# Attention row maxima by blocks of 512 queries, half a unit ahead, in straight code

## The chip, the cores and the metric

One core of a Trainium2 chip runs the whole program in one launch. The metric is device time in microseconds (us) of one execution; the runs' median is compared. PE is TensorE, DVE VectorE, ACT ScalarE, POOL GpSimd, SP the queue from which this kernel issues its DMAs.

## The reference, cut to what matters

A residual block of four stages on x of 2 x 2048 tokens and 256 features: a neural memory, a product-key memory, causal attention, the product-key memory again. Only the attention changes:

```python
Q = (x @ W_dq @ W_uq).reshape(B, S, 16, 16)      # 16 heads of 16
K, V = ...                                        # the same from W_dkv, W_uk, W_uv
scores = einsum('bqhd,bkhd->bhqk', Q, K) / sqrt(16)
attn = softmax(where(causal, scores, -inf))
out = einsum('bhqk,bkhd->bqhd', attn, V).reshape(B, S, 256) @ W_o
```

## The kernel before

`attention_units` works on 8 units; a unit is four heads of one batch row with its 2048 queries and keys. Q and K are held in three bf16 parts each, laid side by side in 96 rows, so that one matmul forms scores of float precision. Three more rows of q hold the negated maximum of each query, in three bf16 parts, and those rows of k hold ones. So the scores, formed with keys on partitions, come out with the maximum already taken off, and Exp follows at once.

A unit has 40 **steps** (qb, kt): four query blocks of 512 (qb), and for each the key tiles of 128 (kt) up to the diagonal: 4, 8, 12 and 16 steps. In a step PE forms the scores of the four heads in two pairs (L1747, with a mask matmul on the diagonal, L1751), ACT takes Exp of each pair (L1838), and one step later PE weighs the values (`weigh_values`, L1762), summing in `p_o`. After a block's last step ACT copies `p_o` out (L1828); PE transposes the copy in an **output turn** (L1733); DVE takes the reciprocal of the sums (L1874), multiplies into `ao` (L1878) and sets a gate (L1882); SP stores `ao` (L1682). There is one `ao`: the multiply waits until the stores before it have landed (L1876).

The maxima come first. A **piece** is one head, one tile of 128 queries and up to 512 keys: PE forms its scores in one bank of a ring of three (L1718, mask L1721) and DVE reduces the bank to 128 maxima (L1855). A unit has 160 pieces. When they are done, DVE reduces over the key blocks (L1860), PE transposes the maxima (L1727), ACT takes the first bf16 part (L1819), DVE the second and third (L1865, L1867, L1869), and SP copies the three rows into q (L1678): a **chain**. PE may not write a bank of the ring before the turn two back has been taken from it; all turns pass through the ring in one order, which PE and DVE share.

The order is made by `attention_plan`. In the prologue PE and DVE go through all 160 pieces of unit 0. In unit n the pieces of unit n+1 are spread over the steps in proportion to their weight, up to step 36; step 37 has the turn of the maxima, and no later step has pieces. Within a step the turns stand in three parts: between the two pairs of scores, behind them, and behind the values. The last unit has no pieces. The output turn of a block comes two steps after its end, that of a unit's last block at the unit's end.

The units run in a loop of two rounds of three units (L1637), and two units of straight code follow. SP's order in unit n is: load unit n+2 into one of three slots (12 DMAs of q and k, L1670, and one of v, L1671) once the unit before is done, store three blocks, copy the maxima rows of unit n+1, store the fourth block. The stages before and behind are held apart by barriers.

Of the kernel before, what the change touches and what calls it, by code (L numbers as in the profile page):

```python
# [9 lines left out]
P = 128  # L10
# [4 lines left out]
BLK = 512  # L15
# [5 lines left out]
ONE = 1  # L21
# [1394 lines left out]
AH, DK, DC = 16, 16, 64  # L1416
HG = 4
# [8 lines left out]
NEG = -1e30  # L1426

# [139 lines left out]
def attention_plan():  # L1567

    steps = [(qb, kt) for qb in range(QB) for kt in range(STEP * qb + STEP)]
    weight = [2 * 2 * (BLK - P * max(0, kt - STEP * qb)) + 400 for qb, kt in steps]
    pieces = [("max", h, qt, kb) for h in range(HG) for qt in range(QT) for kb in range(qt // STEP + 1)]
    cost = [min(BLK, (qt + 1) * P - kb * BLK) + 120 for _, h, qt, kb in pieces]
    until = len(steps) - 3
    share, done, k, turns = sum(cost) / sum(weight[:until]), 0.0, 0, []
    passed = 0.0
    for i in range(len(steps)):
        passed += weight[i] * share
        here = []  # L1580
        while k < len(pieces) and (done + cost[k] / 2 < passed or i == until - 1):
            here.append(pieces[k])
            done += cost[k]
            k += 1
        if i == until:
            here.append(("m",))
        turns.append(here)
    ends = [i for i, (qb, kt) in enumerate(steps) if kt == STEP * qb + STEP - 1]
    for qb, e in enumerate(ends[:-1]):
        turns[e + 2].append(("o", qb))  # L1590
    return steps, turns, ends, pieces


def attention_units(nc, sem, qk_dram, v_dram, ao_dram, ident_dram):

    steps, turns, ends, pieces = attention_plan()
    NST, RING, SLOTS = len(steps), 3, 3  # L1600
    TURNS = sum(map(len, turns)) + 1
    FIRST = len(pieces) + 1
    assert TURNS % RING == 0
    with ExitStack() as ctx:
# [3 lines left out]
        def pb(name, shape):  # L1608
# [8 lines left out]
        part_max, row_max = sb("part_max", [P, HG * QT, QB]), sb("row_max", [P, P])  # L1617
        m_rows, m_rest = sb("m_rows", [HG * QT, M_ROWS, P], BF16), sb("m_rest", [HG * QT, P])
        out_t, ao, recip = sb("out_t", [P, BLK]), sb("ao", [P, STEP, GD]), sb("recip", [P, STEP, HG])
        p_s = [pb(f"p_s{i}", [P, 2, BLK]) for i in range(2)]  # L1620
        p_o = pb("p_o", [P, BLK])
        p_ring = [pb(f"p_ring{i}", [P, BLK]) for i in range(RING)]
        names = ("ident_loaded", "made", "mask_zero", "turn_ready", "turn_taken", "row_max_ready", "m_first", "m_steps", "m_ready",
                 "m_loaded", "s_ready", "prob_ready", "pv_done", "out_done", "out_copied", "ao_steps", "ao_ready", "ao_stored",
                 "floor_set", "ones_set")
# [5 lines left out]
        def above(eng, what, value):  # L1631
            if not isinstance(value, int) or value > 0:
                eng.wait_ge(what, ONE + value)

        def units(eng, unit):

            with eng.Fori(0, NU // SLOTS) as i:  # L1637
                for slot in range(SLOTS):
                    unit(i * SLOTS + slot, slot, i)
            for n in range(NU // SLOTS * SLOTS, NU):  # L1640
                unit(n, n % SLOTS, n // SLOTS)
# [20 lines left out]
        @block.sync  # L1662
        def _(sp):
            sp.dma_start(ident[:], ident_dram).then_inc(s["ident_loaded"], 16)

            def load(n, slot):
                for r, (pq, pk) in enumerate(PAIRS):
                    for which, tile, part in ((0, q, pq), (1, k, pk)):
                        src = qk_dram[which, part, bass.ds(n * GD, GD), :].rearrange("(h d) t -> d h t", d=DK)
                        sp.dma_start(tile[slot][r * DK:(r + 1) * DK, :, :], src).then_inc(loaded[slot], 16)  # L1670
                sp.dma_start(v[slot][:].rearrange("p t h c -> p (t h c)"), v_dram[bass.ds(n, 1), :, :].rearrange("n p c -> (n p) c")).then_inc(loaded[slot], 16)  # L1671

            def rows(n, slot):

                sp.wait_ge(s["m_ready"], ONE + n + 1)
                for a in range(M_ROWS):
                    dst = q[slot][KS_ROWS + a:KS_ROWS + a + 1, :, :].rearrange("o h t -> o (h t)").rearrange("o (x p) -> o x p", p=P)
                    sp.dma_start(dst, m_rows[:, a, :]).then_inc(s["m_loaded"], 16)  # L1678

            def store(n, qb):  # L1680
                sp.wait_ge(s["ao_ready"], ONE + n * QB + qb + 1)
                sp.dma_start(ao_dram[bass.ds(n, 1), qb * BLK:(qb + 1) * BLK, :].rearrange("n (t p) c -> p (n t) c", p=P),  # L1682
                             ao[:]).then_inc(s["ao_stored"], 16)

            def unit(n, slot, it):
                static = isinstance(n, int)
                if not static or n + 2 < NU:

                    sp.wait_ge(s["pv_done"], ONE + n * NST)
                    load(n + 2, (slot + 2) % SLOTS)  # L1690
                for qb in range(QB - 1):
                    store(n, qb)
                if not static or n + 1 < NU:
                    rows(n + 1, (slot + 1) % SLOTS)
                store(n, QB - 1)

            for n in range(2):
                load(n, n)
            rows(0, 0)
            units(sp, unit)  # L1700
            sp.wait_ge(s["ao_stored"], ONE + 16 * NU * QB)

        def turn_base(n):
            return n * TURNS + FIRST

        @block.tensor
        def _(pe):
            def ring(number, index):

                above(pe, s["turn_taken"], number - (RING - 1))  # L1710
                return p_ring[index % RING]

            def take_max(number, index, piece, slot):
                _, h, qt, kb = piece
                bank = ring(number, index)
                n = min(BLK, (qt + 1) * P - kb * BLK)
                diagonal = kb == qt // STEP
                last = nc.tensor.matmul(bank[:, 0:n], q[slot][0:KS_ROWS, h, qt * P:(qt + 1) * P],  # L1718
                                        k[slot][0:KS_ROWS, h, kb * BLK:kb * BLK + n], start=True, stop=not diagonal)
                if diagonal:  # L1720
                    last = nc.tensor.matmul(bank[:, n - P:n], identb[:], mask_rows[:], start=False, stop=True)  # L1721
                last.then_inc(s["turn_ready"], 1)

            def turn_maxima(number, index, n):
                bank = ring(number, index)
                pe.wait_ge(s["row_max_ready"], ONE + n + 1)
                nc.tensor.transpose(bank[:, 0:P], row_max[:], ident[:]).then_inc(s["turn_ready"], 1)  # L1727

            def turn_output(number, index, n, qb):
                bank = ring(number, index)  # L1730
                pe.wait_ge(s["out_copied"], ONE + n * QB + qb + 1)
# [4 lines left out]
            def scores(n, slot, i, between):  # L1736
                qb, kt = steps[i]
                off = P * max(0, kt - STEP * qb)
                for pair in range(2):
                    if pair:  # L1740
                        between()

                    above(pe, s["prob_ready"], n * 2 * NST + max(2 * i + pair - 1, 0))
                    for j in range(2):
                        h = 2 * pair + j
                        diagonal = kt >= STEP * qb
                        last = nc.tensor.matmul(p_s[pair][:, j, off:BLK], k[slot][0:KS_ROWS + M_ROWS, h, kt * P:(kt + 1) * P],  # L1747
                                                q[slot][0:KS_ROWS + M_ROWS, h, qb * BLK + off:(qb + 1) * BLK],
                                                start=True, stop=not diagonal)
                        if diagonal:  # L1750
                            last = nc.tensor.matmul(p_s[pair][:, j, off:off + P], identb[:], mask_cols[:], start=False, stop=True)  # L1751
                    last.then_inc(s["s_ready"], 1)

            def weigh_values(n, slot, i):
                qb, kt = steps[i]
                off = P * max(0, kt - STEP * qb)
                pe.wait_ge(s["prob_ready"], ONE + n * 2 * NST + 2 * i + 2)
# [3 lines left out]
                for h in range(HG):  # L1761
                    last = nc.tensor.matmul(p_o[32 * h:32 * h + 32, off:BLK], v[slot][:, kt, h, :], prob[i % 2][:, h, off:BLK],  # L1762
# [353 lines left out]
```

## Time and profile before

| what | us |
|---|---|
| median of 3 runs | 3795.75 (3792.96 to 3796.88) |
| the profiled execution, its own time | 3786.28 |
| its span, first to last instruction | 3784.5 |
| PE busy in the span | 3256.7 (86%) |
| DVE busy | 2943.4 (78%) |
| ACT busy | 1597.5 (42%) |
| prologue of the attention units, first piece to first scores | 90.7 |
| units 0 to 7, to PE's last output turn | 865.5 |

The profile shows one execution. Its times count from the span's start; a unit's time is taken from PE's first scores of one unit to those of the next. The attention units are about a quarter of the span; nothing else is touched.

### The profile page before, as it was taken

The numbers are of one execution on the slowest core, as the hardware profiler recorded it, in microseconds if no ns is written. First come the engines' busy times: TensorE is split into PE (matmuls) and PEld (weight loads), VectorE is DVE, ScalarE is ACT, GpSimd is POOL, SyncE is SP. The second block draws the span as 40 slices with busy tenths as digits, with TensorE's granted clock in tenths as the row PEclk, the third lists the DMA queues.
The fourth block names the chain that finished last, engine by engine and source line by source line (L and its number), as shares of the span: only waits on it lengthen the run. The fifth ranks groups of instructions, "written<-read, shape, count | busy, mean of one in ns | idle before, by whom it ended". The sixth has DMA issues, their size and how long they took to land. (4 is left out here: it accounts for less than half of the span.)

```text
span 3784.5 us, 81506 instructions
## 1 busy us (share of the span) xinstructions
PE 3256.7 (86%) x29418; PEld 2271.4 (60%) x29418; DVE 2943.4 (78%) x8846; ACT 1597.5 (42%) x2173; POOL 708.5 (19%) x324
## 2 busy tenths in 40 slices
PE   4798379999999996559999999998468999999997
PEld 3587257787877775423334334333346877777786
DVE  3433599999999995548888788870579999999996
ACT  1211154444444431412666566666154444444441
POOL 0000033333333332020000000000023333333333
PEclk8799699999999998766999999999789999999999
DMA  6313700000000002693113333001810000000000
GB/s 214 107 47 96 235 9 10 13 16 19 11 19 10 19 10 63 215 183 47 24 32 52 51 52 52 6 6 34 265 49 4 15 19 10 19 10 19 13 13 15
DMA packets 203972, 198.98 MB, mean 53 GB/s; under 512 B 48246, under 2 KB 181686, under 8 KB 202166
## 3 DMA queue, kind: packets, MB, share of 16 engines
q1 hardware_dynamic: 203574, 193.65, 20.2%
q8 instruction: 253, 4.15, 0.5%
q14 instruction: 145, 1.19, 0.1%
HBM read 124.98 MB, written 68.22 MB: 51 GB/s over the span
## 5 line engine op out<-in xcount | busy, mean ns | idle before, releaser
L609 PE MATMUL f_p_route<-f_x_w,f_y_hot 128*128 128x64 f16 x8192 | 899.1, 193 | 81.9 <-DVE f_weighted L888 70.5
L622 PE MATMUL f_p_hid<-f_xtc,f_kin_t 128*128 128x256 f16 x6144 | 855.3, 273 | 25.4 <-issue 13.9
L633 PE MATMUL f_p_out<-f_kout,f_hidden 128*128 128x256 f16 x6144 | 856.0, 274 | 16.0 <-POOL f_hidden L531 15.9
L531 POOL TENSOR_TENSOR f_hidden<-f_weighted,f_hidden 128x1024 f16<-128x1024 f32 x256 | 609.9, 2383 | 1267.5 <-DVE f_x_w L878 1261.3
L1855 DVE TENSOR_REDUCE at_part_max<-at_p_ring 128x1 f32<-128x512 f32 (+3 forms) x1280 | 696.7, 603 | 138.3 <-PE at_p_ring L1721 71.9
L609 PEld LDWEIGHTS f_p_route<-f_x_w,f_y_hot 128*128 128x128 f16 x8192 | 691.4, 98 | 132.6 <-issue 107.0
L633 PEld LDWEIGHTS f_p_out<-f_kout,f_hidden 128*128 128x128 f16 x6144 | 602.4, 98 | 193.9 <-issue 118.6
L1838 ACT ACTIVATE at_prob<-at_p_s 128x1024 f32<-128x1024 f32 (+3 forms) x640 | 541.1, 895 | 294.4 <-PE at_p_s L1747 168.2
L622 PEld LDWEIGHTS f_p_hid<-f_xtc,f_kin_t 128*128 128x128 f16 x6144 | 599.8, 98 | 104.3 <-issue 26.9
L726 ACT CAST f_hidden<-f_weighted 128x1024 f16<-128x1024 f32 x256 | 343.1, 1340 | 525.2 <-DVE f_weighted L888 525.2
L721 ACT ACTIVATE f_hidden<-f_p_hid 128x512 f32<-128x512 f32 x512 | 301.1, 594 | 462.0 <-PE f_p_hid L622 460.9
L1718 PE MATMUL at_p_ring<-at_k,at_q 96*128 96x512 bf16 (+3 forms) x1280 | 427.9, 377 | 45.8 <-DMA at_v<-v 41.3
L1747 PE MATMUL at_p_s<-at_q,at_k 99*128 99x512 bf16 (+3 forms) x1280 | 354.4, 350 | 13.0 <-DMA at_q<-at_m_rows 5.0
L1718 PEld LDWEIGHTS at_p_ring<-at_k,at_q 96*128 96x128 bf16 x1280 | 119.5, 98 | 388.2 <-DVE at_part_max L1855 267.3
L888 DVE TENSOR_TENSOR f_weighted<-f_hidden,f_p_route 128x1024 f32<-128x1024 f32 x256 | 310.0, 1211 | 18.9 <-issue 12.0
L873 DVE TENSOR_TENSOR f_y_hot<-f_y_iota,f_yq 128x2048 f16<-128x2048 f16 x256 | 315.6, 1233 | 0.0
L878 DVE TENSOR_TENSOR f_x_w<-f_hot,f_shares 128x2048 f16<-128x2048 f16 x256 | 311.1, 1215 | 0.0
L590 PE MATMUL f_p_sim<-f_wct,f_xn 128*128 128x512 f32 x512 | 267.7, 613 | 48.8 <-ACT f_xn L689 44.0
L1762 PE MATMUL at_p_o<-at_prob,at_v 128*32 128x512 f32 (+3 forms) x2560 | 300.3, 541 | 0.1
L515 POOL IOTA f_rank_iota<- 128x64 uint16 x2 | 0.4, 212 | 1553.1 <-POOLq L372 1553.1
L812 DVE FIND_INDEX8 f_top_key<-f_top,f_sim 128x8 uint16<-128x64 f32 x1024 | 200.2, 216 | 0.0
L871 DVE TENSOR_TENSOR f_hot<-f_y_iota,f_xq 128x1024 f16<-128x1024 f16 x256 | 192.9, 754 | 1.1
(253 smaller groups left out, 3254.8 us busy)
## 6 DMA issues: line engine op xcount, KB each, us to landing
at_q<-qk SPq DMA_DIRECT2D x48, 256.0 KB, 15.4
at_k<-qk SPq DMA_DIRECT2D x48, 256.0 KB, 17.2
f_ln_xin<-x SPq DMA_DIRECT2D x16, 512.0 KB, 7.1
xt<-f_ln_xt SPq DMA_DIRECT2D x32, 256.0 KB, 5.2
f_kin_t<-kin_t SPq DMA_DIRECT2D x8, 1024.0 KB, 8.7
f_hidden<-in_L_ffn_key_out SPq DMA_DIRECT2D x8, 1024.0 KB, 6.9
f_xt_in<-xt SPq DMA_DIRECT2D x32, 256.0 KB, 2.8
f_xres<-x SPq DMA_DIRECT2D x32, 256.0 KB, 2.7
```

The source lines that it names most:

```text
L531: nc.gpsimd.tensor_tensor(lo, weighted[s % WR], hi, ALU.subtract).then_inc(lo_ready, 1)
L609: last = nc.tensor.matmul(p_route[:, t, :], y_hot[:, s % HR, t // PAIR, :, t % PAIR], x_w[:, s % HR, half, t // PAIR, :, t % PAIR], start= ...
L622: last = nc.tensor.matmul(p_hid[g % 2][:, xp % 2, :], kin_t[:, a, dh, xp * P:(xp + 1) * P], xt[slot][:, b, dh, :], start=i % 6 == 0, stop= ...
L633: last = nc.tensor.matmul(p_out[:, u, :], parts[slot][:, xp, u * P:(u + 1) * P, a], kout[:, b, xp, :], start=g == 0 and i == 0, stop=xp == ...
L726: nc.scalar.copy(hi, weighted[s % WR]).then_inc(hi_ready, 1)
L873: nc.vector.tensor_tensor(y_hot[:, s % HR, :, :, :], y_iota[:].unsqueeze(1).to_broadcast(tall), tokens(yq[slot], tall), ALU.is_equal)
L878: nc.vector.tensor_tensor(x_w[:, s % HR, :, :, :, :], hot[:].unsqueeze(1).to_broadcast(both), shares[slot][:, s, :, :].rearrange("p h (t k ...
L888: nc.vector.tensor_tensor(weighted[s % WR], h, p_route[:].rearrange("p t (u x) -> p x u t", u=2), ALU.mult).then_inc(routed, 1)
L1718: last = nc.tensor.matmul(bank[:, 0:n], q[slot][0:KS_ROWS, h, qt * P:(qt + 1) * P], k[slot][0:KS_ROWS, h, kb * BLK:kb * BLK + n], start=Tr ...
L1747: last = nc.tensor.matmul(p_s[pair][:, j, off:BLK], k[slot][0:KS_ROWS + M_ROWS, h, kt * P:(kt + 1) * P], q[slot][0:KS_ROWS + M_ROWS, h, qb ...
L1838: nc.scalar.activation(prob[i % 2][:, 2 * pair:2 * pair + 2, off:BLK], p_s[pair][:, :, off:BLK], ACT.Exp).then_inc(s["prob_ready"], 1)
L1855: nc.vector.reduce_max(part_max[:, h * QT + qt, kb:kb + 1], p_ring[index % RING][:, 0:n], axis=AX.X).then_inc(s["turn_taken"], 1)
```

## The change

The maxima go by blocks of 512 queries in place of whole units: each of the 32 blocks has its own chain, with 16 rows in place of 64. The prologue holds the pieces of unit 0's first two blocks only. From there on the pieces run ahead of the scores by up to 0.56 of a unit (`LEAD`), at 1.4 times the pace of the steps until that lead is reached (`CATCH_UP`), and in the last unit too, as far as there are any. A block's maxima turn comes first in the step behind its last piece. DVE takes the first bf16 part, which ACT took. The rows of a block go into q by 12 DMAs (three parts, four heads). All output turns, those at a unit's end too, come two steps after the block's end. All 320 steps are straight code, on every engine. SP's order follows the plan: the load in step 1 of a unit, then that step's rows and stores.

```diff
+RING = 3
+LEAD, CATCH_UP = 0.56, 1.4
...
 def attention_plan():
+    steps = [(n, qb, kt) for n in range(NU) for qb in range(QB) for kt in range(STEP * qb + STEP)]
+    weight = [2 * 2 * (BLK - P * max(0, kt - STEP * qb)) + 400 for n, qb, kt in steps]
+    unit_weight = float(sum(weight)) / NU
...
+    def cost(piece):
+        _, n, h, qt, kb = piece
+        return min(BLK, (qt + 1) * P - kb * BLK) + 120
...
+    AHEAD = 2
+    first = last_of[AHEAD - 1] + 1
+    prologue = pieces[:last_of[0] + 1 + RING] + [("m", 0)] + pieces[last_of[0] + 1 + RING:first]
+    k, done, passed = first, sum(map(cost, pieces[:first])) / unit_cost, 0.0
+    begin, turns, closed = done, [], [b for b in range(AHEAD) if b > 0]
+    for g in range(len(steps)):
+        passed += weight[g] / unit_weight
+        target = min(begin + CATCH_UP * passed, LEAD + passed)
+        here = [("m", b) for b in closed]
+        closed = []
+        while k < len(pieces) and done + cost(pieces[k]) / unit_cost / 2 < target:
             here.append(pieces[k])
+            done += cost(pieces[k]) / unit_cost
+            if k in last_of.values():
+                closed.append(pieces[k][1] * QB + pieces[k][3] // STEP)
             k += 1
         turns.append(here)
...
+    for b, e in enumerate(ends[:-1]):
+        turns[e + 2].append(("o", b))
...
         @block.sync
...
+            def rows(b):
+                n, qb = b // QB, b % QB
+                sp.wait_ge(s["m_ready"], ONE + b + 1)
                 for a in range(M_ROWS):
+                    for h in range(HG):
+                        dst = q[n % SLOTS][KS_ROWS + a:KS_ROWS + a + 1, h, qb * BLK:(qb + 1) * BLK].rearrange("o (x p) -> o x p", p=P)
+                        sp.dma_start(dst, m_rows[h * STEP:(h + 1) * STEP, a, :]).then_inc(s["m_loaded"], 16)
...
             for n in range(2):
+                load(n)
+            for turn in prologue:
+                if turn[0] == "m":
+                    rows(turn[1])
+            for g in range(NST):
+                n = steps[g][0]
+                if steps[g][1:] == (0, 1) and n + 2 < NU:
+                    sp.wait_ge(s["pv_done"], ONE + g - 1)
+                    load(n + 2)
+                for turn in turns[g]:
+                    if turn[0] == "m":
+                        rows(turn[1])
+                    if turn[0] == "o":
+                        store(turn[1])
...
         @block.tensor
...
+            for g in range(NST):
+                if steps[g][2] == 0:
+                    pe.wait_ge(s["m_loaded"], ONE + (starts.index(g) + 1) * 16 * M_ROWS * HG)
+                a, b = (len(turns[g]) + 1) // 3, (2 * len(turns[g]) + 1) // 3
+                scores(g, 0)
+                take_turns(turns[g][:a])
+                scores(g, 1)
+                take_turns(turns[g][a:b])
+                if g:
+                    weigh_values(g - 1)
+                take_turns(turns[g][b:])
...
         @block.vector
...
+                if piece == closing[b]:
+                    dve.wait_ge(s["turn_taken"], ONE + number)
+                    nc.vector.reduce_max(row_max[:, 0:ROWS], part_max[b % 2][:, :, 0:qt // STEP + 1], axis=AX.X).then_inc(s["row_max_ready"], 1)
+
+            def split_maxima(b):
...
+                above(dve, s["m_loaded"], b * 16 * M_ROWS * HG)
+                nc.vector.tensor_scalar_mul(m_rows[:, 0, :], bank, -1.0).then_inc(s["m_steps"], 1)
...
+            def normalise(b):
...
                 nc.vector.reciprocal(recip[:], bank[:, :, :, DK]).then_inc(s["ao_steps"], 1)
-                above(dve, s["ao_stored"], (n * QB + qb) * 16)
+                above(dve, s["ao_stored"], b * 16)
```

## Rows read from the trace of the kernel before

**Rows 1.** The windows view: prologue, units 1, 2, 3, 6, 7, part of 3.

```profile
core 0: us, PE busy (x) PEld busy (x) DVE busy (x) ACT busy (x) POOL busy (x), PEclk, DMA share, GB/s
1671.96:1762.63 90.67, 80.79 (x226) 21.24 (x226) 84.85 (x164) 0.27 (x1) 0.00 (x0) 0.50 0.34 45
1875.56:1986.10 110.54, 109.17 (x788) 43.84 (x786) 91.47 (x176) 69.36 (x85) 0.00 (x0) 1.00 0.30 44
1986.10:2100.72 114.62, 109.45 (x788) 43.82 (x785) 92.22 (x179) 69.47 (x85) 0.00 (x0) 0.99 0.29 45
2100.72:2215.04 114.32, 112.35 (x785) 45.17 (x786) 91.05 (x173) 70.91 (x86) 0.00 (x0) 0.98 0.29 41
2436.11:2546.63 110.52, 109.06 (x787) 43.47 (x785) 91.31 (x176) 69.97 (x85) 0.00 (x0) 1.00 0.03 6
2546.63:2628.10 81.47, 77.31 (x562) 22.82 (x559) 2.96 (x12) 69.04 (x84) 0.00 (x0) 1.00 0.03 7
2100.00:2105.00 5.00, 4.28 (x20) 2.40 (x21) 1.69 (x4) 2.92 (x3) 0.00 (x0) 0.50 1.04 135
```

**Rows 2.** The tile view of at_v from 1650 to 1660: issue and landing.

```profile
L1671 SPq DMA_DIRECT2D at_v<-v x1: 3057/3057/3057, 1655.3 to 1655.3; - x1
...
DMA to landing us min/median/max: 46.7/46.7/46.7
```

**Rows 3.** The timeline of PE: the loop edge, unit 6 beginning.

```profile
2100.72 0.60 PE L1747 MATMUL at_p_s<-at_q,at_k 99*128 99x512 bf16 x1 [3.79 <-issue]
...
2435.62 0.66 PE L1733 MATMUL at_p_ring<-at_ident,at_out_t 128*128 128x128 f32 x4 [0.78 <-ACT at_out_t L1828]
```

**Rows 4.** The timeline at unit 2's end, where unit 3's maxima are closed.

```profile
2089.81 0.69 DVE L1855 TENSOR_REDUCE at_part_max<-at_p_ring 128x1 f32<-128x512 f32 x1 [0.30 <-PE at_p_ring L1721]
...
2090.53 0.42 DVE L1860 TENSOR_REDUCE at_row_max<-at_part_max 128x64 f32<-128x256 f32 x1
...
2091.01 0.33 PE L1727 MATMUL at_p_ring<-at_ident,at_row_max 128*128 128x128 f32 x1 [0.34 <-DVE at_row_max L1860]
...
2092.03 0.28 DVE L1865 SCALAR_TENSOR_TENSOR at_m_rest<-at_p_ring,at_m_rows 64x128 f32<-64x128 f32 x1 [1.07 <-ACT at_m_rows L1819]
...
2092.34 0.22 DVE L1867 CAST at_m_rows<-at_m_rest 64x128 bf16<-64x128 f32 x1
...
2092.60 0.28 DVE L1869 TENSOR_TENSOR at_m_rows<-at_m_rest,at_m_rows 64x128 bf16<-64x128 f32 x1
```

**Rows 5.** The tile view of at_m_rows: DMAs of the maxima rows and landing.

```profile
L1678 SPq DMA_DIRECT2D at_q<-at_m_rows x24: 469/588/597, 1758.9 to 2543.9; - x24
...
DMA to landing us min/median/max: 2.1/2.2/2.4
```

**Rows 6.** The timeline of SP at unit 1's start (13 loads in all).

```profile
1876.77 0.38 SPq L1682 DMA_DIRECT2D attn_rows<-at_ao  x1
1877.46 0.36 SPq L1670 DMA_DIRECT2D at_q<-qk  x1
...
1883.36 0.36 SPq L1671 DMA_DIRECT2D at_v<-v  x1
```

**Rows 7.** The tile view of at_v from 1883 to 1884.

```profile
L1671 SPq DMA_DIRECT2D at_v<-v x1: 358/358/358, 1883.4 to 1883.4; - x1
...
DMA to landing us min/median/max: 25.3/25.3/25.3
```

**Rows 8.** The tile view of at_ao from 1891 to 1893.

```profile
L1682 SPq DMA_DIRECT2D attn_rows<-at_ao x1: 412/412/412, 1891.9 to 1891.9; - x1
...
DMA to landing us min/median/max: 17.1/17.1/17.1
```

**Rows 9.** The tile view of at_ao over the whole span: all 32 stores.

```profile
DMA to landing us min/median/max: 1.9/2.0/18.4
```

**Rows 10.** The timeline of DVE at unit 1's first output.

```profile
1890.94 0.25 DVE L1874 RECIPROCAL at_recip<-at_p_ring 128x16 f32<-128x16 f32 x1
1891.22 0.42 DVE L1878 TENSOR_TENSOR at_ao<-at_p_ring,at_recip 128x256 f32<-128x256 f32 x1
```

More of the change, by code:

```diff
@@ L1567, in attention_plan @@
 def attention_plan():
[L1571 to L1581, printed above, removed]
+    steps = [(n, qb, kt) for n in range(NU) for qb in range(QB) for kt in range(STEP * qb + STEP)]
@@ new lines, in attention_plan, with block_pieces @@
+    weight = [2 * 2 * (BLK - P * max(0, kt - STEP * qb)) + 400 for n, qb, kt in steps]
+    unit_weight = float(sum(weight)) / NU
+    def block_pieces(n, qb):
+        return [("max", n, h, qt, kb) for h in range(HG) for qt in range(STEP * qb, STEP * qb + STEP) for kb in range(qb + 1)]
+    def cost(piece):
+        _, n, h, qt, kb = piece
+        return min(BLK, (qt + 1) * P - kb * BLK) + 120
+    blocks = [(n, qb) for n in range(NU) for qb in range(QB)]
+    starts = [steps.index((n, qb, 0)) for n, qb in blocks]
@@ new lines, in attention_plan @@
+    ends = [s + STEP * qb + STEP - 1 for s, (n, qb) in zip(starts, blocks)]
+    pieces = [p for b in blocks for p in block_pieces(*b)]
+    unit_cost = float(sum(map(cost, pieces))) / NU
+    last_of = {}
+    for k, (_, n, h, qt, kb) in enumerate(pieces):
+        last_of[n * QB + qt // STEP] = k
+    AHEAD = 2
+    first = last_of[AHEAD - 1] + 1
+    prologue = pieces[:last_of[0] + 1 + RING] + [("m", 0)] + pieces[last_of[0] + 1 + RING:first]
+    k, done, passed = first, sum(map(cost, pieces[:first])) / unit_cost, 0.0
@@ L1584, in attention_plan @@
             k += 1
-        if i == until:
-            here.append(("m",))
         turns.append(here)
[L1588 to L1591, printed above, removed]
-def attention_units(nc, sem, qk_dram, v_dram, ao_dram, ident_dram):
[L1599 to L1603, printed above, removed]
+    assert k == len(pieces) and not closed
@@ new lines, in attention_plan @@
+    for b, e in enumerate(ends[:-1]):
+        turns[e + 2].append(("o", b))
+    for g, here in enumerate(turns):
+        for turn in here:
+            assert turn[0] != "m" or g + 3 <= starts[turn[1]], (g, turn)
+    return steps, turns, starts, ends, prologue, [pieces[last_of[b]] for b in range(len(blocks))]
+def attention_units(nc, sem, qk_dram, v_dram, ao_dram, ident_dram):
+    steps, turns, starts, ends, prologue, closing = attention_plan()
+    NST, SLOTS, ROWS = len(steps), 3, HG * STEP
@@ L1631, in above, with unit_loaded @@
         def above(eng, what, value):
-            if not isinstance(value, int) or value > 0:
+            if value > 0:
                 eng.wait_ge(what, ONE + value)
[L1635 to L1641, printed above, removed]
+        def unit_loaded(eng, n):
+            eng.wait_ge(loaded[n % SLOTS], ONE + (n // SLOTS + 1) * 16 * N_LOADS)
         @block.gpsimd
@@ L1685, in unit @@
[L1685 to L1695, printed above, removed]
-            for n in range(2):
-                load(n, n)
@@ L1706, in _ @@
+            store(len(ends) - 1)
+            sp.wait_ge(s["ao_stored"], ONE + 16 * len(ends))
         @block.tensor
         def _(pe):
-            def ring(number, index):
-                above(pe, s["turn_taken"], number - (RING - 1))
[L1711 to L1716, printed above, removed]
+            number = 0
@@ L1720, in take_max @@
                 if diagonal:
-                    last = nc.tensor.matmul(bank[:, n - P:n], identb[:], mask_rows[:], start=False, stop=True)
+                    last = nc.tensor.matmul(bank[:, cols - P:cols], identb[:], mask_rows[:], start=False, stop=True)
                 last.then_inc(s["turn_ready"], 1)
[L1724 to L1727, printed above, removed]
@@ L1729, in turn_output, with turn_maxima @@
-            def turn_output(number, index, n, qb):
-                bank = ring(number, index)
-                pe.wait_ge(s["out_copied"], ONE + n * QB + qb + 1)
+                number += 1
+            def turn_maxima(b):
+                nonlocal number
+                above(pe, s["turn_taken"], number - (RING - 1))
+                pe.wait_ge(s["row_max_ready"], ONE + b + 1)
+                nc.tensor.transpose(p_ring[number % RING][:, 0:P], row_max[:], ident[:]).then_inc(s["turn_ready"], 1)
+                number += 1
@@ L1754, in weigh_values, with take_turns @@
[L1754 to L1757, printed above, removed]
+                number += 1
+            def take_turns(of_step):
+                for turn in of_step:
+                    if turn[0] == "o":
+                        turn_output(turn[1])
+                    elif turn[0] == "m":
+                        turn_maxima(turn[1])
+                    else:
+                        if turn[1] and turn[2:] == (0, 0, 0):
+                            unit_loaded(pe, turn[1])
+                        take_max(turn)
@@ new lines, in scores @@
+            def scores(g, pair):
+                n, qb, kt = steps[g]
+                slot, off = n % SLOTS, P * max(0, kt - STEP * qb)
+                above(pe, s["prob_ready"], 2 * g + pair - 1)
+                for j in range(2):
+                    h = 2 * pair + j
+                    diagonal = kt >= STEP * qb
+                    last = nc.tensor.matmul(p_s[pair][:, j, off:BLK], k[slot][0:KS_ROWS + M_ROWS, h, kt * P:(kt + 1) * P],
+                                            q[slot][0:KS_ROWS + M_ROWS, h, qb * BLK + off:(qb + 1) * BLK],
+                                            start=True, stop=not diagonal)
+                    if diagonal:
+                        last = nc.tensor.matmul(p_s[pair][:, j, off:off + P], identb[:], mask_cols[:], start=False, stop=True)
+                last.then_inc(s["s_ready"], 1)
@@ L1798, in _ @@
             pe.wait_ge(s["ident_loaded"], ONE + 16)
             pe.wait_ge(s["made"], ONE + 3)
-            pe.wait_ge(loaded[0], ONE + 16 * N_LOADS)
-            for c, piece in enumerate(pieces):
-                take_max(c, c, piece, 0)
-            turn_maxima(FIRST - 1, FIRST - 1, 0)
+            unit_loaded(pe, 0)
+            take_turns(prologue)
             pe.wait_ge(s["ones_set"], ONE + SLOTS)
-            units(pe, unit)
+            for g in range(NST):
[9 more added lines that the diff above has]
+                take_turns(turns[g][b:])
@@ L1846, in _, with copy_out @@
-            first_part(0)
-            units(act, unit)
+            def copy_out(b):
+                act.wait_ge(s["pv_done"], ONE + ends[b] + 1)
+                above(act, s["ao_ready"], b)
+                nc.scalar.copy(out_t[:], p_o[:]).then_inc(s["out_copied"], 1)
+            for g in range(NST):
+                n, qb, kt = steps[g]
+                off = P * max(0, kt - STEP * qb)
+                for pair in range(2):
+                    act.wait_ge(s["s_ready"], ONE + 2 * g + pair + 1)
+                    above(act, s["pv_done"], g - 1)
+                    nc.scalar.activation(prob[g % 2][:, 2 * pair:2 * pair + 2, off:BLK], p_s[pair][:, :, off:BLK],
+                                         ACT.Exp).then_inc(s["prob_ready"], 1)
+                if g - 1 in ends:
+                    copy_out(ends.index(g - 1))
```

205 lines of the change are left out of this document (68 added, 137 removed).

## The prediction

> **What bounds the kernel now.** I read the page's slices first: the attention units are slices 18 to 28, with PE at nine tenths. Then I cut the stage into prologue and units with the windows view [rows 1]. The reader is to see three things. The prologue takes 90.7 us with DVE busy 84.85 of it: it reduces 160 banks of scores to maxima while ScalarE idles, so DVE bounds it. A unit with pieces takes 110.5 us with PE busy 109.2 and DVE 91.5: PE bounds it. The last unit, with no pieces, takes 81.5 us with PE busy 77.3. So 160 pieces cost PE 109.2 - 77.3 = 31.9 us, and DVE 84.85 us.
>
> The sum is made against the profiled execution: 3786.3 us, span 3784.5. The median of the runs is 3795.75, 9.5 us more; I carry the difference over to the median.
>
> **The change, part by part.** From the new plan's weights and costs, block by block: the prologue keeps the first two blocks of unit 0, 48 pieces, 0.272 of a unit's piece cost. Pieces then run at 1.4 times the pace until step 28 of unit 0, at the normal pace after, and end at step 297 of 320, so 0.56 of the last unit has none.
>
> 1. Prologue. DVE needs 0.272 x 84.85 = 23 us and a chain of 2, so it would be through at about 1697. But the first scores need block 0's maxima rows, which SP issues near 1681 (16 pieces, 7 us, and the chain), behind the loads of units 0 and 1. The last of these, unit 1's v, was issued at 1655.3 and took 46.7 us, to 1702.0 [rows 2]. First scores at 1702.3 in place of 1762.6: -60.3 (-65 if the rows don't queue).
>
> 2. The other 112 pieces now run where PE is the bound: 0.728 x 31.9 = +23.2. The last unit waited 81.5 - 77.3 = 4.2 us on others, mostly Exp; 0.56 of that remains: -1.9.
>
> 3. Straight code. The edge of the loop costs PE a gap of 3.79 us, and the unit behind it 114.3 in place of 110.5, since its first 5 us run at a granted clock of 0.50, the lower level of 1.2 GHz [rows 1, 3]. Both go: -7.6. At each unit's end PE waits 0.78 us for the last copy [rows 3], as the output's turn comes two steps later now: 7 x 0.78 = -5.5. More code to fetch I cost at nothing: unit 6 ran as straight code in 110.5, like unit 1 inside the loop [rows 1].
>
> 4. Chains: 32 in place of 8. In the trace DVE's last reduce begins at 2089.81, the row maximum follows, PE transposes at 2091.01 after a wait of 0.34 [rows 4]. There PE had both pairs of scores to do meanwhile; now it has one, 0.55 us less, and a smaller row maximum saves about 0.2. So 0.7 of wait and 0.2 for the transpose: 30 x 0.9 - 7 x 0.6 = +23. Ends: +3 (the transpose alone) and +50 (1.8 each, DVE a bank behind). The four DVE operations take 0.22 to 0.28 each [rows 4]; the new multiply has no row and lies between these two. With the waits that is some 9 us per unit on DVE, hidden under PE (91.5 + 9 of 110), except in 5.
>
> 5. Catch-up. For 0.72 of a unit DVE has 1.008 units of pieces, 85.5, and 10.5 for chains and outputs: 96; PE has 0.72 x 77.3 + 1.008 x 31.9 + 3.6 = 91: +5.
>
> 6. Row DMAs: 12 per block in place of 3 per unit. At the 0.59 us that one costs SP (64 partitions then, 4 now) 7.1 us, plus 2 for the chain and 2.2 to land [rows 5]: 11 us. Unit 0's blocks 2 and 3 have three steps, about 9 us: +5. In later units the maxima of block 3 and of the next unit's block 0 close three steps apart, and the second chain waits until the first's rows have landed, about 0.7 seven times: +5. Ends 0 and +15.
>
> Sum so far: -60.3 + 23.2 - 1.9 - 13.1 + 23 + 5 + 10 = **-14**; with the ends -39 to +20.
>
> 7. The store behind the load. This is the step that decides. Today a unit's last output is stored before SP issues the load of the unit after next: store at 1876.77, first load 1877.46, v at 1883.36 [rows 6]. In the new order, step 1 of unit n issues the 13 loads first, then the 12 row DMAs of block 2, then unit n-1's last store. What a small transfer pays there is in the trace: v lands 25.3 us after 1883.4, at 1908.7 [rows 7], and a store issued at 1891.9 lands 17.1 us later, at 1909.0 [rows 8], while the median of 32 stores is 2.0 and the largest 18.4 [rows 9]. A store behind a load lands when the load is through. Today nobody waits for it: the next output comes eight steps later. In the new order the next output is unit n's first, at step 5, and its multiply waits in DVE's order until every earlier store has landed (there is one ao). Behind it on DVE are all later maxima; PE's ring of three banks fills, and PE stands.
>
> Price, from the unit's first scores: the load waits for PV of the unit before, now in step 0, so it starts at about +2.5; 31.6 us from first issue (1877.46) to the store's landing (1909.0) make +34.1; the multiply of 0.42 [rows 10] then lets PE on at +34.7. DVE reached this point at 1890.94, +15.4 [rows 10]; a chain, the moved output turn and the moved PV add 1.9, and PE has 0.7 of work left: it stands from +18.0. Lost: 16.7. After so long a stand the clock starts at the lower level; a gap of 3.79 cost the unit behind it 3.8 (114.3 - 110.5) [rows 1, 3], which may hold other losses too: I take 3. 19.7 for each of units 1 to 5 (unit 0 has no store before its load; units 6 and 7 load nothing): **+98**. Ends: 14.5 each (DVE 2 us later, no clock cost), +73, and 22.5 (load 2 us longer, 3.8 for the clock), +112.
>
> Total: -14 + 98 = **+84**: 3870 for the profiled execution, **3880** for the median.
>
> **Rivals.** A: *the store lands early.* Then only -14 is left, 3782, faster. The sign turns where the hold costs under 14/5 = 2.8 us per unit. For it: the median landing of 2.0. Against it: the store of rows 8 was issued 8.5 us after the last load and still landed with it. The Trainium skill, "DMA: Bandwidth & Descriptors", section "Queues, rings and completion order", says that completion is not in order of issue per issuing engine, since a DMA may use few of the 16 engines; by that rule A would come. Here rows 8 disagree for this very store.
>
> B: *DVE becomes the bound.* PE and DVE wait for each other at each chain and the ring of three is too short: 3 us per chain in place of 0.9, 30 x 2.1 = +63 on top: 3943. For it: DVE at 100 of 110. Against: today's chain costs PE 0.34.
>
> C: *the change doesn't give the short hold nor the gain.* Should the hold fall on PE at block 2's rows alone (they too are behind the load, landing at about +34 where their block starts at +31), 3 us five times cancel the 14: 3796, no change.
>
> **How the numbers follow.** Forecast 0.80, A 0.11, B 0.05, C 0.04. The forecast's own ends are -39 + 73 = +34 and +20 + 112 = +132; both extremes of everything together are unlikely, so the range runs from +38 to +122: 3834 to 3918, which leaves out A, B, C and little of the forecast. 0.2% is 7.6 us, about what a measurement of this kernel can tell from no change. Faster is A, 0.11; same is C, 0.04; slower 0.85.
>
> **What would show it.** First scores near 1702. A DVE gap of 15 to 19 us before the multiply into ao, five times, released by the store of ao, with PE standing in front of at_p_ring and the granted clock low after it; landings near 20 us for those five stores (unit 0's first store lies behind a load too, and nobody waits for it). PE's waits for at_row_max near 0.7 each. Units 1 to 5 near 132 us and unit 6 near 113. If units 1 to 5 take 113 like unit 6, step 7 is wrong and A is right.

## The result, and the profile after

The changed kernel takes 3885.0 us (median of 4 runs, 3879.3 to 3885.2), the kernel before beside it 3794.4 (4 runs): a ratio of 1.024, 95% interval 1.0227 to 1.0252. The forecast was 3880, in a range of 3834 to 3918, slower with a chance of 0.85. The profiled execution took 3885.06 us, its span is 3883.3.

The windows view of the changed kernel, columns as in [rows 1]: the prologue, units 0, 1, 2, 5, 6 and 7, then two pieces of unit 1.

```profile
1675.57:1706.82 31.25, 22.73 (x82) 7.56 (x82) 24.42 (x54) 0.00 (x0) 0.00 (x0) 0.50 0.94 126
1706.82:1850.30 143.48, 128.94 (x837) 48.52 (x838) 118.93 (x238) 71.04 (x83) 0.00 (x0) 0.94 0.24 33
1850.30:1983.49 133.19, 111.64 (x792) 43.93 (x788) 95.26 (x193) 70.07 (x84) 0.00 (x0) 0.92 0.26 37
1983.49:2116.20 132.71, 112.01 (x792) 44.09 (x789) 95.37 (x193) 70.17 (x84) 0.00 (x0) 0.92 0.25 37
2381.96:2515.26 133.30, 112.35 (x793) 44.16 (x789) 95.38 (x193) 70.25 (x84) 0.00 (x0) 0.92 0.26 37
2515.26:2626.93 111.67, 109.73 (x793) 43.70 (x789) 95.24 (x193) 70.07 (x84) 0.00 (x0) 1.00 0.03 6
2626.93:2720.76 93.83, 91.32 (x658) 31.14 (x655) 44.35 (x90) 70.07 (x85) 0.00 (x0) 1.00 0.03 7
1875.00:1885.00 10.00, 0.00 (x0) 0.00 (x0) 0.00 (x0) 0.00 (x0) 0.00 (x0) 0.50 1.00 180
1890.00:1895.00 5.00, 5.00 (x28) 1.90 (x27) 3.58 (x7) 2.44 (x3) 0.00 (x0) 0.88 0.00 0
```

The prologue fell from 90.67 to 31.25 us. Against that, units 1 to 5 take 133 each, 665 in all (1850.30 to 2515.26), where they took 560.6 (1875.56 to 2436.11 in [rows 1]). Unit 6, which has the same work but loads nothing, takes 111.7. The row of unit 7 stops 0.6 us short of the end of its last output turn, to which [rows 1] counts; up to there the unit takes 94.5. From 1875 to 1885 no engine does anything, the clock has fallen to 0.50 and the DMA engines are full: that is the hold.

On the page itself PE's row of slices, 97 us each, shows it less clearly: the seven slices of units 1 to 5, counted from 0 the 19th to the 25th, read 7798779.

```profile
PE   4798379999999984668779877999558999999997
```

The waits of PE and DVE from 1700 to 2722 (total, times, longest):

```profile
DVE at_ao L1874 <- DMA attn_rows<-at_ao: 95.6, 5, 19.9
PE at_p_ring L1730 <- DVE at_ao L1874: 94.2, 5, 19.6
...
PE at_p_s L1773 <- DMA at_q<-at_m_rows: 13.9, 3, 6.8
...
PE at_p_ring L1741 <- DVE at_row_max L1850: 7.4, 16, 1.0
```

The order on SP at unit 1's start, what became of the store (tile view of at_ao, 1866 to 1867), and the end of the hold on DVE and PE; they answer to [rows 6, 8, 10]:

```profile
1852.70 0.35 SPq L1683 DMA_DIRECT2D at_q<-qk  x1
...
1858.26 0.43 SPq L1684 DMA_DIRECT2D at_v<-v  x1
1858.73 7.36 SPq L1692 DMA_DIRECT2D at_q<-at_m_rows  x12
1866.13 0.44 SPq L1697 DMA_DIRECT2D attn_rows<-at_ao  x1
```

```profile
DMA to landing us min/median/max: 20.8/20.8/20.8
```

```profile
1886.96 0.43 DVE L1874 TENSOR_TENSOR at_ao<-at_p_ring,at_recip 128x256 f32<-128x256 f32 x1 [19.88 <-DMA attn_rows<-at_ao]
1887.43 0.69 DVE L1845 TENSOR_REDUCE at_part_max<-at_p_ring 128x1 f32<-128x512 f32 x1
1887.44 0.61 PE L1730 MATMUL at_p_ring<-at_k,at_q 96*128 96x512 bf16 x1 [19.61 <-DVE at_ao L1874]
```

Read from top to bottom: 13 loads, 12 row DMAs, then the store, issued 8 us behind the load's last DMA and landed at 1886.9, when the load was through: its v landed at 1885.0. DVE stood in front of the multiply for 19.88 us; PE, out of banks, for 19.61. Five such holds make the 94.2 us of PE's waits.

### The profile page after: what moved, and what is told of

Its sections match the earlier page's. It is cut to its first block and busy times, and to the rows that moved or that the text cites. A ratio compares the mean times of both kernels' runs of the same rounds, so it can differ in the third digit from the quotient of the medians.

```text
span 3883.3 us, 78904 instructions
## 1 busy us (share of the span) xinstructions
PE 3247.9 (84%) x29442; PEld 2275.0 (59%) x29442; DVE 2975.8 (77%) x8973; ACT 1602.9 (41%) x2164; POOL 708.3 (18%) x324
## 5 line engine op out<-in xcount | busy, mean ns | idle before, releaser
L1845 DVE TENSOR_REDUCE at_part_max<-at_p_ring 128x1 f32<-128x512 f32 (+3 forms) x1280 | 705.9, 603 | 161.1 <-PE at_p_ring L1730 85.4
L1730 PE MATMUL at_p_ring<-at_k,at_q 96*128 96x512 bf16 (+3 forms) x1280 | 414.8, 363 | 148.5 <-DVE at_ao L1874 94.2
```

The costliest lines, as they stand in the source:

```text
L1730: last = nc.tensor.matmul(bank[:, 0:cols], q[slot][0:KS_ROWS, h, qt * P:(qt + 1) * P], k[slot][0:KS_ROWS, h, kb * BLK:kb * BLK + cols], st ...
L1845: nc.vector.reduce_max(part_max[b % 2][:, row, kb:kb + 1], p_ring[number % RING][:, 0:cols], axis=AX.X).then_inc(s["turn_taken"], 1)
```

## The experiments

All times are medians, each against runs of the kernel before on the same chip (3791 to 3793 us). A unit's length is read from its first scores on PE to the next unit's.

**Rows and store ahead of the load.**

```diff
-                if steps[g][1:] == (0, 1) and n + 2 < NU:
-                    sp.wait_ge(s["pv_done"], ONE + g - 1)
-                    load(n + 2)
                 for turn in turns[g]:
...
+                if steps[g][1:] == (0, 1) and n + 2 < NU:
+                    sp.wait_ge(s["pv_done"], ONE + g - 1)
+                    load(n + 2)
```

Expected: 

> The hold theory: in units 1 to 5 the last output's store and block 2's rows lie behind the 13 loads on SP's queue. Units 1 to 5 took 132.6 to 133.3 us and unit 6, which loads nothing, 111.7: 21.3 us each, 106 in all. With both ahead of the load, units 1 to 5 take 111 to 115 us and the time is 3770 to 3795, against 3885. The store lands in 2 to 4 us. Rival, the store is not the cause (the shorter lead or the 30 chains are): units 1 to 5 stay above 125 us and the time above 3845. Rival, the hold moves to the next output, whose predecessor's store then lies behind the load: a DVE wait of 5 us or more before the multiply into ao at the unit's second output, time 3800 to 3830.

Measured: 3830.8 us, ratio 1.0109 (1.0092 to 1.0126); units 1 to 5 took 119 to 124. The last rival came, 1 us above its upper end (3830): the hold moved. Waits of DVE, and the tile view of at_ao from 1865 to 1872, the unit's first output:

```profile
DVE at_ao L1874 <- DMA attn_rows<-at_ao: 40.9, 5, 9.0
```

```profile
L1697 SPq DMA_DIRECT2D attn_rows<-at_ao x1: 432/432/432, 1866.8 to 1866.8; - x1
...
DMA to landing us min/median/max: 27.6/27.6/27.6
```

The last output's store now lands in about 2 us, but the unit's *first* output is stored at 1866.8, just behind the load's v, and lands 27.6 us later; the second output's multiply waits 6 to 9 us for it, and PE behind it 7.7 us per unit on average.

**Two ao, SP's order left alone.**

```diff
-sb("ao", [P, STEP, GD])
+[sb(f"ao{i}", [P, STEP, GD]) for i in range(2)]
...
-                above(dve, s["ao_stored"], b * 16)
+                above(dve, s[f"ao_stored{b % 2}"], b // 2 * 16)
```

Expected: 

> SP's order is left alone, so the store still lands about 20 us late; only the one ao is doubled, so that the unit's first multiply no longer waits for it. Hold theory (store, then multiply in DVE's order): DVE's wait of 19 us goes, units 1 to 5 fall from 133 to 111 to 117 us; what is left is PE's wait for block 2's rows at step 12, 0 to 5 us per unit, since these still lie behind the load: time 3775 to 3810. Rival, the rows behind the load are as bad as the store: PE waits 10 us or more at step 12 of each of the five units, time above 3830.

Measured: 3816.8 us, 1.0066 (1.0048 to 1.0083); units 1 to 5 at 118 to 122. No wait in front of the multiply is left. The hold theory's upper end (3810) was passed by 7 us, since block 2's rows cost more than the 0 to 5 us per unit foreseen:

```profile
PE at_p_s L1774 <- DMA at_q<-at_m_rows: 35.3, 8, 7.4
```

Three of the eight are unit 0's; the other five are step 12 of units 1 to 5, 3.9 to 5.5 us each, and with the low clock behind them these units are 8 us longer than unit 6 (119.9 on average for 111.7).

**The store alone ahead of the load**, block 2's rows behind it (in the loop over SP's turns the "o" turns are taken before the load, the "m" turns after it).

Expected: 

> Only the store goes ahead of the load; block 2's rows stay behind it. Hold theory: as with two ao, 3775 to 3810, store landing 2 to 4 us, PE waiting 0 to 5 us at step 12 for the rows. The difference to rows and store first is the price of the late rows, expected 0 to 20 us over five units. Rival, rows matter more than the store: above 3830.

Measured: 3850.3 us, 1.0159 (1.0142 to 1.0176). The rival is right here: the rows cost more than expected.

```profile
PE at_p_s L1774 <- DMA at_q<-at_m_rows: 65.8, 8, 11.2
```

Five of the eight are step 12 of units 1 to 5, 10.7 to 11.2 us each. They are longer than with two ao, since SP now waits for the output before it issues the load: its last store goes at +7.8 us in unit 1 (1859.3) and the load behind it, where the load began at +2.4. In the changed kernel PE waited for no rows in these units: the hold in front of the multiply had covered this wait. So behind each load there is more than one late transfer, and the stalls overlap: taking one away uncovers the next.

**The stores on ScalarE's queue**, issued one step later; SP's order otherwise as in the change.

```diff
-                    if turn[0] == "o":
-                        store(turn[1])
...
+                if g - 3 in ends:
+                    store(ends.index(g - 3))
```

(`store` now stands in ScalarE's program and calls `act.dma_start`.)

Expected: 

> All 32 stores are issued by ScalarE instead of SP, one step later than the output's turn; SP keeps loads and rows in the old order. If the store is late because it stands behind the loads in one engine's queue, it now lands in 2 to 6 us although the load is running, units 1 to 5 fall to 111 to 118 us and the time to 3775 to 3815. If it is late because the DMA engines are full, whichever queue it comes from, it still takes 10 us or more to land, DVE still waits 8 us or more five times, and the time stays above 3830.

Measured: 3874.3 us, 1.0222 (1.02 to 1.0244, 2 runs). DVE still waits, 85.9 us in five holds; the second of the two cases came. Waits of DVE, and the tile view of at_ao for unit 1's first store:

```profile
DVE at_ao L1874 <- DMA attn_rows<-at_ao: 85.9, 5, 17.7
```

```profile
L1814 ACTq DMA_DIRECT2D attn_rows<-at_ao x1: 394/394/394, 1853.0 to 1853.0; - x1
...
DMA to landing us min/median/max: 26.3/26.3/26.3
```

The DMA view from 1853 to 1862 and from 1862 to 1878 (q1 is SP's queue, q10 ScalarE's: packets, MB, share of 16 engines):

```profile
q1 hardware_dynamic: 323, 1.06, 103.5%
```

```profile
q1 hardware_dynamic: 565, 2.40, 94.9%
q10 hardware_dynamic: 500, 0.13, 10.9%
```

For 10.8 us, to 1863.7, no packet of the store moved (9.7 to 11.1 us in the six stores of this run that were issued during a load); then the two queues' packets went almost one for one, 500 of the store beside 565 of SP's queue, until the load was nearly done. So a queue of its own does not bring the store past the load: the DMA engines were full before and after its first packet (103.5%, then 94.9 + 10.9). The Trainium skill, "DMA: Bandwidth & Descriptors", section "Issuing engines are not separate DMA queues", says that transfers started by different engines run on the same 16 DMA engines and interleave; from 1863.7 on the trace agrees. Why the first packet came only then no run here settles.

**The same store order in the kernel before.** The units are straight code in both of the next two; only the first has a unit's last store behind the next unit's load.

```diff
                     load(n + 2, (slot + 2) % SLOTS)
+                if n:
+                    store(n - 1, QB - 1)
...
-                store(n, QB - 1)
+                if n == NU - 1:
+                    store(n, QB - 1)
```

Expected: 

> The kernel before, its units written out as straight code, with one thing of the new order: the last output of a unit is stored behind the load that the next unit issues, where it was stored ahead of it. The next output is due 15.4 us into the unit, and nothing else is changed. Theory (a store behind the load lands when the load is through, and the next multiply into the one ao waits for it): DVE waits 16 to 21 us five times before the multiply into ao, units 1 to 5 take 128 to 134 us in place of 110.5, and the time is 95 to 115 us above the straight kernel of before alone: 3875 to 3905. Rival, the hold needs the new plan (chains of 4 blocks, short lead): below 3830.

Expected of straight code alone: 

> The kernel before with its units as straight code alone. By the prediction's step 3 the loop's edge (a gap of 3.79 us and a unit behind it 3.8 us longer) goes: 5 to 9 us less than before, units 1 to 6 all at 110.5, about 3784 against 3791.6. Rival, fetching more code costs as much as the edge: no difference, or slower.

Measured: 3871.8 us, 1.0212 (1.0196 to 1.0227), with the store behind the load; 3782.8, 0.998 (0.9971 to 0.9989), without. The store's order alone costs 89 us, a little under the 95 to 115 expected, in a kernel that has none of the change's plan. DVE's waits, 15.6 us each on average, are a little under the 16 to 21 expected, too.

```profile
DVE at_ao L1878 <- DMA attn_rows<-at_ao: 78.1, 5, 16.1
...
PE at_p_ring L1718 <- DVE at_ao L1878: 76.3, 5, 15.7
```

Its units 1 to 5 take 127.9 to 129.5. Of 18 us lost in each, 15.3 are the stand; the rest goes with the low clock behind it (in units 1 and 2 PE is busy 1.8 and 2.8 us longer than in unit 6 with as many matmuls, at a mean granted clock of 0.93 in place of 1.00). Straight code is worth 8.3 us: units 2 and 3, which had the loop's edge between them, took 110.5 and 110.8.

**Two ao, and rows and store ahead of the load.** Both edits above together.

Expected: 

> Both edits together: two ao, and rows and store ahead of the load. With the store first alone the hold moved to the unit's second output (DVE waited 40.9 us in five units); with two ao alone PE waited 35.3 us for rows. Theory: these were the whole rest of the loss, so units 1 to 5 take 111 to 114 us like unit 6 (111.7) and the time is 3770 to 3790, as fast as before or a little faster. Rival, every block has another small transfer that is caught behind the load (block 3's rows or a later store): units 1 to 5 above 116 us, time above 3800.

Measured: 3774.4 us, 0.9959 (0.9943 to 0.9974). Unit 1, in the windows view:

```profile
1847.84:1959.50 111.66, 109.72 (x792) 43.70 (x789) 95.26 (x193) 70.09 (x84) 0.00 (x0) 1.00 0.30 44
```

Units 1 to 5 are as long as unit 6, 111.7. The load runs as before (DMA share 0.30) and nobody waits for it. The stores behind it are still late: that of unit 1's first output takes 27.3 us from issue to landing. With two ao this costs nothing.

**The loads spread**, one ao.

```diff
-                    load(n + 2)
...
+                if g in part_at:
+                    if g > 1:
+                        sp.wait_ge(s["pv_done"], ONE + g - 1)
+                    load_part(*part_at[g])
```

`part_at` gives one of the 13 DMAs to each step from step 1 of the unit two before; unit 1's go to steps 0 to 12 of unit 0, unit 2's to steps 14 to 26.

Expected: 

> One ao as in the changed kernel, but the load is no longer issued in one go: one of its 13 DMAs behind the turns of each step, from step 1 of the unit two before; unit 1's load in steps 0 to 12 of unit 0, unit 2's in steps 14 to 26. If the transfers of rows and outputs are late only because some 30 us of transfers stand ahead of them, then each finds at most one or two DMAs of about 2.4 us ahead: store and rows land in 2 to 7 us, no hold of 8 us or more is left, units 1 to 5 take 111 to 115 us, the first scores come at about 1697 in place of 1706.8 and unit 0's waits for rows (7 us) go: time 3755 to 3785. Rival, small transfers are slow whenever a load runs at all, and now it runs longer: rows cost PE 2 us or more per block, time above 3800.

Measured: 3771.7 us, 0.994 (0.9926 to 0.9953), with one ao. This edit changes two things, since a step's turns now also stand ahead of its load DMA, as in the first experiment: in unit 1 the last output of unit 0 is stored at +12.35 and the first DMA of the load follows at +12.84. What the spreading adds is the distance to that experiment, 3830.8 to 3771.7; 7.3 us of it lie in the prologue. There the unit's first output waited behind all 13 DMAs and landed 27.6 us later; here it goes at +17.5 behind four of them and lands in 7.1 to 8.7 us. The tile view of at_ao over the whole span:

```profile
DMA to landing us min/median/max: 2.0/2.0/8.7
```

Stores land in at most 8.7 us (2 to 7 expected), in place of 22.9. Units 1 to 5 take 111.7. First scores come 24.3 us after the first piece (31.25 in the change). Unit 0 missed what was expected: 4.3 of the 7 us of waits for rows stay, and it takes 143.4 us as in the change.

**A faster catch-up on top of it**: `CATCH_UP` 1.6 in place of 1.4.

Expected: 

> The spread loads with CATCH_UP 1.6 in place of 1.4: unit 0's block 2 is closed at step 8 in place of 9 and block 3 at 19 in place of 21, and the rest as it was. In the run with spread loads PE waited 4.3 us for block 2's and 3's rows in unit 0, and the 10 us behind the first of these waits had a granted clock of 0.54. Theory: these waits and the low clock behind them go, time 3 to 8 us less, 3764 to 3769. Rival, unit 0 is bound by DVE while it catches up (119 of 143 us busy): the wait moves from the rows to the maxima and the time stays within 2 us of 3771.7, or grows.

Measured: 3763.2 us, 0.992 (0.9905 to 0.9934), the best of the study and 1 us below the expected 3764 to 3769. Unit 0 with the loads spread, then with the faster catch-up; the second row of each is a stretch of it:

```profile
1701.44:1844.86 143.42, 131.86 (x839) 49.31 (x838) 120.55 (x241) 71.17 (x83) 0.00 (x0) 0.93 0.38 63
...
1745.00:1755.00 10.00, 8.46 (x30) 2.96 (x30) 5.22 (x9) 4.05 (x5) 0.00 (x0) 0.54 0.84 139
```

```profile
1698.13:1833.21 135.08, 126.53 (x839) 48.06 (x838) 119.66 (x241) 70.96 (x83) 0.00 (x0) 0.98 0.42 67
...
1745.00:1755.00 10.00, 9.24 (x50) 2.97 (x49) 9.38 (x20) 4.22 (x5) 0.00 (x0) 1.00 0.87 179
```

8.3 us less, all in unit 0: PE's waits for rows (4.3) are gone, and PE's busy time falls by 5.3 for as many matmuls, as its clock no longer drops behind them (0.54 and 1.00 in the two stretches). Unit 0 was not bound by DVE as the rival had it.

**A whole unit of maxima ahead again**, first on the kernel with two ao and the rows and store first, then on the one with spread loads.

```diff
-LEAD, CATCH_UP = 0.56, 1.4
+LEAD, CATCH_UP = 1.0, 1.4
...
-    AHEAD = 2
+    AHEAD = 4
```

(The prologue then takes each block's chain three pieces into the next block.)

Expected, with two ao: 

> On top of two ao with rows and store first: the prologue takes all four blocks of unit 0 again (a whole unit ahead, as before the change), still by blocks, with 32 chains and 12 row DMAs each, straight code. Theory: the half unit trades a prologue of 91.9 us (straight kernel of before) against one of 31.8, and pays 140.4 in place of 111.7 for unit 0 and 93.7 in place of about 81 for the last: a net gain of about 20. So prologue 91 to 96 us, units 0 to 6 at 111.7, last unit 80 to 82, time 3788 to 3802 against 3774.4. The rest of its distance to the straight kernel of before (3782.8), 5 to 20 us, is then the price of 24 more chains and of the row DMAs, which the prediction took as 23 and 5. Rival, the shorter prologue is worth its full 60 us or nothing: above 3820, or at 3775.

Expected, with spread loads: 

> The spread loads, with the prologue of a whole unit again (four blocks ahead, LEAD 1.0; unit 1's load in one go behind unit 0's). With the load in one go the same lead gave 3877, since the next chain's first operation waited 58.2 us in all for rows that lay behind the load (one m_rows); with the loads spread that should go. Theory: prologue 93, units 0 to 6 at 111 to 114, last unit 81.5: 25 to 35 us more than the spread loads alone (3771.7), 3790 to 3810; the net worth of the shorter prologue is then 20 to 35 us and not 60. Its distance to the straight kernel of before (3782.8), 8 to 25 us, is the price of chains by blocks. Rival, the shorter prologue is worth its full 60 us: above 3825.

Measured: 3877.3 us (1.0224, 1.0208 to 1.0239) and 3816.1 (1.006, 1.0036 to 1.0083). The first missed its expected 3788 to 3802 by 75 us and told something else: at this lead the chains fall into the load, and a third small transfer is caught. There is one m_rows, so DVE's first step of a chain waits until the rows of the one before have landed, once in the prologue and once in each of units 0 to 5:

```profile
DVE at_m_rows L1864 <- DMA at_q<-at_m_rows: 58.2, 7, 10.0
...
PE at_p_ring L1737 <- DVE at_m_rest L1866: 51.8, 7, 9.0
```

The second, with that wait gone, is 44 us above the spread loads, over its expected 25 to 35, and 33 us above the straight kernel of before, where 8 to 25 were expected as the price of chains by blocks. Its first unit, a middle one and the last:

```profile
1769.87:1886.23 116.36, 112.33 (x779) 44.67 (x777) 96.22 (x192) 70.17 (x83) 0.00 (x0) 0.97 0.26 41
2003.47:2117.47 114.00, 109.96 (x793) 43.53 (x789) 95.42 (x193) 70.66 (x84) 0.00 (x0) 1.00 0.27 43
2577.21:2659.20 81.99, 78.31 (x573) 23.16 (x571) 4.22 (x17) 69.42 (x85) 0.00 (x0) 1.00 0.03 7
```

From the first piece to the first scores this kernel takes 91.8 us, the spread loads alone 24.3. The first unit is 27.1 us shorter here than with the spread loads alone (143.4), and the last 12.2. So the shorter prologue is worth 67.5 - 27.1 - 12.2 = 28 us. The rest is units 1 to 6, which take 114 to 118 at this lead and 111.7 at the other, 20.8 us more in all. Of these, 13.4 are waits of PE: 12.0 us in place of 5.3 for row maxima, 11.7 in place of 5.0 for the maxima of pieces. Another 7 go with a mean granted clock of 0.97 in units 1 and 6, where PE is busy 113.2 us each in place of 109.7. Why the chains fit worse at this lead, and why the clock falls there, was not followed further.

## Why the prediction was right, step by step

The time and the mechanism were right; several terms were not, and that the total came within 5 us is in part luck: the hold and unit 0 cost 8.5 and 9.6 us more than foreseen, and against them the chains and row DMAs of units 1 to 7 cost some 7 and 5 us less. The ends of the sum ahead of step 7 are off, too: by the terms' own ends it runs from -49 to +18, not from -39 to +20 (the low end left out that of the row DMAs). With step 7's ends the stated range lies within either.

| step | predicted | measured, and from what |
|---|---|---|
| 1 prologue | -60.3 | -59.4 (31.25 for 90.67); PE waited 6.77 for block 0's rows, as foreseen |
| 7 the hold | +98, 19.7 each | +106.5, 21.3 each (133.0 - 111.7) |
| 3 straight code | -7.6, edges -5.5 | -8.3 in time (straight code alone); the edges' wait of 0.78 is gone |
| 4 chains, net of the edges | +2.2 per unit | +1.2 per unit (111.7 for 110.5) |
| 6 row DMAs in units 1 to 7 | +5 | 0: no chain and no block waited for rows there |
| unit 0 in all (2, 4, 5, 6) | about +21 | +30.6 (143.5 for 112.9) |
| the last unit (2) | about +12 | +13.0 (94.5 for 81.5, to the last turn's end) |

The first scores came at 1706.8, 4.5 us after the 1702.3 foreseen, but attention itself began 3.6 us later in this execution. Outside attention the span grew by 9.1 us, which other runs of the study show too without any tie to the edit; inside it by 89.7, against 84 forecast.

**Step 7 was the right place and nearly the right size.** PE stood 18.8 us per unit (94.2 / 5) where 16.7 were foreseen. It stood from +17.5 in place of +18.0, and the store landed 1.6 to 2.1 us behind the load's v, where [rows 7, 8] have 0.3 between them; the load began at +2.4, as foreseen. The other 2.5 of the 21.3 are close to the 3 taken for the clock. That the store's order alone does it is shown by the kernel before with its last store moved. Without the hold (two ao, rows and store ahead of the load) the change is 0.4% faster than before, -15.5 us on 3791, where the sum without step 7 was -14.

**What the step left out.** It took the store for the cause and the rows for a possible 3 us (rival C). The runs show a family: every small transfer issued from the load's start until some 30 us later is late, and the hold in front of the multiply only came first. Rows and store first: the next store costs PE 7.7 us per unit. Two ao: the rows cost 4 to 5.5. Store alone first: the rows cost 11. A longer lead: m_rows costs 6 to 9. Undoing the one stall that the prediction named gave back a third to two thirds of the 106 us (35 to 68).

**Chains were overpriced.** PE waited 7.4 us at 16 of the chains for the row maximum and not 0.7 at each of 30; the rest found pieces or values to do meanwhile. **Unit 0 was underpriced** by about 10 us: waits for rows of 7 us (5 foreseen) are followed by a low clock, for which step 6 had no term. The faster catch-up bears that out: with the waits gone, unit 0 is 8.3 us shorter, though more pieces stand early in it, too.

Rival A fell: in none of the 13 traces did a store land ahead of the load DMAs that were under way at its issue, on either engine's queue. The section of the Trainium skill that it cites, "Queues, rings and completion order" in "DMA: Bandwidth & Descriptors", says that completion need not keep the order of issue, not that a small transfer gets ahead. Here none did. Rival B fell too: DVE is busy 95 of 111.7 us in a unit, and beside the five holds PE waits 10.1 us for the maxima of pieces and 7.4 for row maxima in the whole stage.

## What to carry to other kernels

When a change reorders work, look at what one engine issues behind a bulk transfer: each small transfer in the 30 us after it inherits its landing time, and each buffer that such a transfer frees can become a wait for someone. A second buffer takes the wait away and leaves the transfer late. Or spread the bulk transfer over the steps (here one of 13 DMAs a step; all 13 take some 32 us) with a step's small ones ahead of it: that left no stall in units 1 to 5 with a single ao, and with the faster catch-up it made the half-unit lead 0.8% faster than the kernel before, 0.2% of it by straight code (3782.8). And after the removal of one stall, read the waits again before the gain is booked: behind the same load the next one may stand.

## What the runs showed of the hardware

A second issuing engine gave a small store no way around a load: issued on ScalarE's queue 5.4 us behind the load's first DMA it took 26.3 us to land, on SP's 13.4 us behind it 20.8. Its first packet moved only 10.8 us after its issue, and then 500 of its packets (0.13 MB, nearly all of 256 B) went beside 565 of SP's queue (2.40 MB) in 16 us: shared by packets, not by bytes. A store of the same size in fewer packets was not tried. A row DMA of 4 partitions costs SP as much as one of 64 did: 12 take 7.36 us, 0.57 us to issue each beside 0.588 in [rows 5]. What a unit loses beyond the stand itself hardly grows with the stand: 3.4 us behind stands of 4.7 (two ao) and 10.9 (store alone first), 2.5 behind 18.8, with the granted clock at 0.50, the lower level of 1.2 GHz, as PE goes on.
